# The first context block of a cross-attention is split inside the setup block instead of behind its border

### What does this kernel compute?

```python
def _L0_xattn_ref(x, context, Wq, Wk, Wv, Wo, bo):
    q = (x @ Wq).reshape(b, n, h, d).transpose(0, 2, 1, 3)
    k = (context @ Wk).reshape(b, -1, h, d).transpose(0, 2, 1, 3)
    v = (context @ Wv).reshape(b, -1, h, d).transpose(0, 2, 1, 3)
    sim = jnp.einsum('bhid,bhjd->bhij', q, k) * scale
    attn = jax.nn.softmax(sim, axis=-1)
    out = jnp.einsum('bhij,bhjd->bhid', attn, v)
    out = out.transpose(0, 2, 1, 3).reshape(b, n, h * d)
    return out @ Wo + bo
...
x = x + _L0_xattn_ref(_layernorm(x, axis=-1), ctx_768, ...)   # x: 512 x 512, ctx_768: 8192 x 384
x = x + _L0_attn_ref(...)
x = x + _L0_ffn_ref(...)
```

### What does the change do?

The first context block gets a tile of its own, `ctxT0`, that is allocated ahead of the setup. In the setup's block ScalarE makes its high part behind the high parts of `wk`, and GpSimd makes its low part. The loop of the keys stage does this for blocks 1 to 15 only. Even blocks use `ctxT0`, odd ones `ctxT1`, and the two semaphores that count high and low parts are allocated ahead of both stages.

```diff
--- before.py
+++ after.py
@@ -155,6 +155,8 @@
             pool.wait_ge(ident_zero, 1)
             pool.affine_select(out=t.ident[:], in_=t.ident[:], compare_op=ALU.not_equal, fill=1.0, base=0,
                                pattern=[[-1, P]], channel_multiplier=1).then_inc(ident_ready, 1)
+            pool.wait_ge(t.ctx_hi, 1)
+            pool.tensor_tensor(t.ctxT[:, 1], t.ctx_raw[:, 0], f32(t.ctxT[:, 0]), ALU.subtract).then_inc(t.ctx_lo, 1)
 
         @block.vector
         def _(dve):
@@ -207,6 +209,8 @@
             act.wait_ge(wk_loaded, 16)
             for c in range(CT):
                 act.activation(t.wk[:, 0, c, :], wk_raw[:, c, :], ACT.Copy).then_inc(w_hi, 1)
+            act.wait_ge(t.ctx_loaded[0], 16)
+            act.activation(t.ctxT[:, 0], t.ctx_raw[:, 0], ACT.Copy).then_inc(t.ctx_hi, 1)
             for g in range(G):
                 act.wait_ge(q_full, g + 1)
                 act.activation(t.q[:, 0, g, :], psQ[:, g % 2, :], ACT.Copy).then_inc(q_hi, 1)
@@ -251,13 +255,12 @@
     with ExitStack() as ctx:
         sb = lambda name, shape, dt=F32: ctx.enter_context(nc.sbuf_tensor(name, shape, dt))
         sem = lambda name: passing(nc, t, name)
-        ctxT = sb("ctxT", [P, 2, 2, CT, SB], F32R)
+        ctxT, ctx_hi, ctx_lo = (t.ctxT, sb("ctxT1", [P, 2, CT, SB], F32R)), t.ctx_hi, t.ctx_lo
         k_hi = sb("k_hi1", [P, 3, SB], F32R)
         k_out = sb("k_out", [P, KEY_SLOTS, SB])
         v_out = sb("v_out", [P, 2, G, KT, P])
         work = ctx.enter_context(nc.psum_tensor("work", [P, WORK_BANKS, 512], F32))
         sc = ctx.enter_context(nc.psum_tensor("sc1", [P, 2, 2, SB], F32))
-        ctx_hi, ctx_lo = sem("ctx_hi"), sem("ctx_lo")
         work_full, work_free, k_hi_done = sem("work_full"), sem("work_free"), sem("k_hi1_done")
         sc_full, sc_free = sem("sc1_full"), sem("sc1_free")
         JOBS = 2 * G
@@ -290,9 +293,9 @@
 
         @block.gpsimd
         def _(pool):
-            for j in range(NSB):
+            for j in range(1, NSB):
                 pool.wait_ge(ctx_hi, j + 1)
-                pool.tensor_tensor(ctxT[:, j % 2, 1], t.ctx_raw[:, j % 2], f32(ctxT[:, j % 2, 0]), ALU.subtract)\
+                pool.tensor_tensor(ctxT[j % 2][:, 1], t.ctx_raw[:, j % 2], f32(ctxT[j % 2][:, 0]), ALU.subtract)\
                     .then_inc(ctx_lo, 1)
 
         @block.vector
@@ -310,9 +313,8 @@
                 act.wait_ge(t.ctx_loaded[j % 2], 16 * (j // 2 + 1))
                 if j >= 2:
                     act.wait_ge(work_full, (j - 1) * JOBS)
-                act.activation(ctxT[:, j % 2, 0], t.ctx_raw[:, j % 2], ACT.Copy).then_inc(ctx_hi, 1)
-
-            context_hi(0)
+                act.activation(ctxT[j % 2][:, 0], t.ctx_raw[:, j % 2], ACT.Copy).then_inc(ctx_hi, 1)
+
             for j in range(NSB):
                 for g in range(G):
                     pair, w = j * G + g, key_job(j, g)
@@ -343,7 +345,7 @@
                     pe.wait_ge(ctx_lo, j + 1)
                 for i, (a, b) in enumerate(TERMS):
                     for c in range(CT):
-                        mm = pe.matmul(work[:, w % WORK_BANKS, :], t.wk[:, a, c, g * P:(g + 1) * P], ctxT[:, j % 2, b, c, :],
+                        mm = pe.matmul(work[:, w % WORK_BANKS, :], t.wk[:, a, c, g * P:(g + 1) * P], ctxT[j % 2][:, b, c, :],
                                        start=(i == 0 and c == 0), stop=(i == 2 and c == CT - 1))
                 mm.then_inc(work_full, 1)
 
@@ -354,7 +356,7 @@
                     pe.wait_ge(work_free, w - WORK_BANKS + 1)
                 for i, (a, b) in enumerate(TERMS):
                     for c in range(CT):
-                        mm = pe.matmul(work[:, w % WORK_BANKS, :], ctxT[:, j % 2, a, c, kt * P:(kt + 1) * P],
+                        mm = pe.matmul(work[:, w % WORK_BANKS, :], ctxT[j % 2][:, a, c, kt * P:(kt + 1) * P],
                                        t.wv[:, b, c, half * 512:(half + 1) * 512],
                                        start=(i == 0 and c == 0), stop=(i == 2 and c == CT - 1))
                 mm.then_inc(work_full, 1)
@@ -1662,6 +1664,8 @@
                 t.wk = sb("wk", [P, 2, CT, INNER], F32R)
                 t.wv = sb("wv", [P, 2, CT, INNER], F32R)
                 t.ctx_raw = sb("ctx_raw", [P, 2, CT, SB])
+                t.ctxT = sb("ctxT0", [P, 2, CT, SB], F32R)
+                t.ctx_hi, t.ctx_lo = passing(nc, t, "ctx_hi"), passing(nc, t, "ctx_lo")
                 attention_setup(nc, t, dram)
                 keys_and_maxima(nc, t)
                 nc.clear_and_free_semaphores(t.passing)
```

### Where does the old version spend its time?

How to read it: one execution, slowest core, us unless ns; L and a number is a source line. 1 busy time by engine, 2 the same in 40 slices (tenths; PEclk the granted TensorE clock), 3 DMA queues, 4 the chain that set the end, 5 groups by cost and what they waited for, 6 DMA issues and landing times. The chain is left out here.

```text
span 2511.8 us, 33435 instructions
## 1 busy us (share of the span) xinstructions
PE 2386.3 (95%) x13256; PEld 1512.5 (60%) x13256; DVE 1904.8 (76%) x2473; ACT 1026.3 (41%) x1443; POOL 149.3 (6%) x112
## 2 busy tenths in 40 slices
PE   5999999999998899999999999999998999989897
PEld 4666666666665444444444444444456888877676
DVE  3778878788888888888888888888874876663566
ACT  3333332333332555555555555555542333323322
POOL 0100100100100300000000000000002000005100
PEclk9999999999999899999999999999999999999898
DMA  3223323323332322223322222232221000042100
GB/s 130 90 107 109 105 105 109 105 105 109 105 108 90 127 85 84 85 75 85 85 85 78 85 84 85 72 87 78 85 67 43 1 1 1 1 139 101 47 1 17
DMA packets 109452, 198.54 MB, mean 79 GB/s; under 512 B 11761, under 2 KB 24049, under 8 KB 109297
## 3 DMA queue, kind: packets, MB, share of 16 engines
q1 hardware_dynamic: 109296, 196.40, 24.0%
HBM read 119.56 MB, written 76.81 MB: 78 GB/s over the span
## 5 line engine op out<-in xcount | busy, mean ns | idle before, releaser
L514 DVE TENSOR_TENSOR sums<-sums,probs 128x1024 f32<-128x1024 f32 x496 | 610.5, 1231 | 165.4 <-ACT probs L553 157.4
L305 DVE TENSOR_REDUCE maxima<-sc 128x2 f32<-128x1024 f32 x512 | 603.1, 1220 | 161.0 <-PE sc L372 161.0
L553 ACT ACTIVATE probs<-sc 128x1024 f32<-128x1024 f32 x512 | 512.5, 1022 | 459.2 <-PE sc L581 459.1
L593 PE MATMUL po<-probs,v 128*64 128x512 f32 x2048 | 496.7, 606 | 0.0
L578 PE MATMUL sc<-q,k_hi 64*128 64x512 f32 x2048 | 433.6, 420 | 18.8 <-DVE k_lo L488 18.8
L578 PEld LDWEIGHTS sc<-q,k_hi 64*128 64x128 f32 x2048 | 193.4, 185 | 259.8 <-issue 97.4
L346 PE MATMUL work<-ctxT,wk 128*128 128x512 f32 x1152 | 301.0, 406 | 8.2 <-POOL ctxT L295 8.2
L357 PE MATMUL work<-wv,ctxT 128*128 128x512 f32 x1152 | 300.2, 405 | 0.0
L593 PEld LDWEIGHTS po<-probs,v 128*64 128x64 f32 x2048 | 124.5, 136 | 242.9 <-issue 168.9
L346 PEld LDWEIGHTS work<-ctxT,wk 128*128 128x128 f32 x1152 | 207.5, 189 | 94.2 <-issue 46.2
L357 PEld LDWEIGHTS work<-wv,ctxT 128*128 128x128 f32 x1152 | 207.3, 189 | 85.8 <-issue 46.5
(11 more groups left out here) (234 smaller groups left out, 2307.8 us busy)
## 6 DMA issues: line engine op xcount, KB each, us to landing
keys<-k_out SPq DMA_DIRECT2D x128, 256.0 KB, 2.0
values<-v_out SPq DMA_DIRECT2D x32, 1024.0 KB, 4.3
k_raw<-keys SPq DMA_DIRECT2D x128, 256.0 KB, 2.8
v<-values SPq DMA_DIRECT2D x128, 256.0 KB, 2.6
ctx_raw<-in_ctx SPq DMA_DIRECT2D x16, 768.0 KB, 4.8
w_raw<-in_L_attn_w SPq DMA_DIRECT2D x8, 1024.0 KB, 14.3
w_chunk<-in_L_ffn_w_gate SPq DMA_DIRECT2D x16, 176.0 KB, 2.7
quantised_gate<-w_chunk SPq DMA_DIRECT2D x16, 176.0 KB, 1.8
```

The costliest lines, as they stand in the source:

```text
L305: dve.tensor_reduce(t.maxima[:, j, qt, :, g], sc[:, m % 2], AX.X, ALU.max).then_inc(sc_free, 1)
L514: dve.tensor_tensor(s, s, probs[:, i % PS], ALU.add).then_inc(sum_dve, 1)
L553: act.activation(probs[:, i % PS], sc[:, i % 2], ACT.Exp, scale=SCALE).then_inc(p_done, 1)
L593: mm = pe.matmul(po[heads_of(h), g % 2, :], v[:, pair % VS, kt, heads_of(h)], probs[:, i % PS, h, :], start=(n == 0), stop=(n == PER - 1))
```

### What were the times without the change?

| | before |
|---|---|
| median of 3 runs | 2513.21 us (2512.03 to 2516.26) |
| the profiled execution's own time | 2513.55 us |
| its span in the profile | 2511.8 us |
| TensorE (PE) matmul busy | 2386.3 us, 95% |
| VectorE (DVE) busy | 1904.8 us, 76% |
| ScalarE (ACT) busy | 1026.3 us, 41% |
| GpSimd (POOL) busy | 149.3 us, 6% |
| mean granted TensorE clock | 0.981 |

### What did the forecast say?

TensorE was taken as the engine everything waits for at the start of the keys stage; 4.9 us of earlier start plus 2.8 us of clock gave a 7.7 us gain and 2505.5 us, range 2503.8 to 2508.9 us.

### Did it help?

The kernel needs nearly the same time, 0.25% less.

| | before | after |
|---|---|---|
| median | 2513.09 us (15 runs, 2511.65 to 2516.80) | 2506.99 us (15 runs, 2504.96 to 2509.96) |
| ratio | | 0.9975, 95% interval 0.9968 to 0.9982 |
| the profiled execution's own time | 2513.55 us | 2509.89 us |
| its span | 2511.8 us | 2508.2 us |
| mean granted TensorE clock | 0.981 | 0.981 |

The changed kernel is faster by 6.1 us by the medians, and by 4.5 to 8.0 us by the interval (0.0018 and 0.0032 of 2513.09 us). The execution that was profiled after the change is one of its longer ones, 2.9 us above its median, so the two spans differ by 3.6 us only. The traces are therefore compared first at the place of the change.

The account below looks back on a forecast made before the run.

Parts of the forecast that it names:

- both outcomes of the clock: After the border before the keys stage: TensorE's clock holds 2.4 GHz, time 2505.5 us, or falls, time 2508.3 us.
- the one thought the likelier: TensorE's clock holds 2.4 GHz through the shortened gap before the keys stage, 6 in 10, time 2505.5 us.
- the chain behind the border sets TensorE's start: At the keys stage's start, rounding (1.48 us) and subtraction (3.42 us) delay TensorE; removing them moves all later work forward.
- The idle time: TensorE's gap before the first keys job shrinks from 8.16 to 3.3 us, a shift of 4.9 us.
- the work fits into the setup and delays nobody: In the setup, ScalarE's 4.13 us gap takes the 1.48 us rounding, and idle GpSimd takes the 3.42 us subtraction.
- The step that failed: At the border before the keys stage, a 3.3 us gap probably keeps TensorE at 2.4 GHz, 6 in 10.
- the clock term: The first keys and values jobs, 4.21 and 3.25 us, return to 2.34 us each at 2.4 GHz: 2.8 us gained.
- the slow stretch comes from TensorE's idle time: The clock fell some 4 us into TensorE's idle gap, so the first two jobs took 4.21 and 3.25 us.
- The size of the term when the clock holds: In the first keys and values jobs, 1.87 + 0.91 = 2.8 us gained if TensorE keeps 2.4 GHz.
- the other case, with the fall: TensorE's clock falls at the border before the keys stage anyway: gain only 4.9 us, time 2508.3 us.
- The feared loss by a fall of the clock at a later place: Clock drops in the shorter gap and at a later border, costing over 4.9 us; near 2515 us at worst; slower 0.02.

### Why the prediction held in its time and missed in one step

The main cause of the measured gain is that TensorE starts the stage 5.0 us earlier. Its idle time at the border was 8.16 us and is 3.16 us, because the first block's rounding and subtraction no longer stand between the border and the first keys job. With the rounding alone moved, 1.48 us of work, the idle time went down by 1.46 us. The rest comes from the clock: how much depends on the execution. The medians went from 2513.09 to 2506.99 us. The time fell into the predicted range of 2503.8 to 2508.9 us because the range held both outcomes of the clock (2505.5 us where it holds and 2508.3 us where it falls), so the time says nothing for the one thought the likelier.

- That the chain behind the border sets TensorE's start, and that all later work moves with it: right up to the next stage. The second keys job came 6.58 us earlier, and the next stage, 756 us later, still began 6.5 us earlier. Further on the clock took a part of it away, as told below.
- The idle time, put at 3.3 us and a gain of 4.9 us: right, 3.16 us and 5.0 us. TensorE started 0.32 us behind VectorE's end, where 0.4 us was taken.
- That the work fits into the setup and delays nobody: right. The rounding took 1.47 us in a gap of ScalarE. GpSimd's subtraction took 4.29 us, not 3.42 us, but it ended 20 us before anybody needed it.
- The step that failed: "A gap of 3.3 us ends before the point at which the clock fell, so it probably holds 2.4 GHz." It took the one place where the trace of before showed the fall, 4.1 us behind the last matmul, for a fixed distance that a shorter gap stays clear of. In the first trace of the changed kernel TensorE had been at work again for 0.93 us when the clock fell, at 51.06 us; being back at work did not prevent it. In a second trace of the same kernel, with the same 3.16 us of idle time, it did not fall at all, and with the rounding alone moved it fell 5.0 us behind the last matmul. The moment moves from execution to execution, so the clock term is not one number of 2.8 us. Against the 7.09 us of before it was 1.3 us in the first trace (5.77 us from keys job to keys job) and 2.9 us in the second (4.18 us).
- That the slow stretch comes from TensorE's idle time, and not from the border as such: shown for the long wait of the kernel before, with one trace on each side. With 36 matmuls of no use over nearly the whole of it, and the border and the chain of rounding and subtraction left as they were, the clock held, the first two keys jobs stood 4.09 us apart instead of 7.09 us, and the kernel took 2510.62 us against 2512.64 us; nine of its ten executions were faster than all 26 of the kernel before. For the gap of 3.16 us it is not shown. With 14 such matmuls in it the clock held and the two jobs stood 4.18 us apart, but they did so as well in one of the two traces with the gap left empty.
- The size of the term when the clock holds, 2.8 us: 2.9 us. The most likely time was put at 2505.5 us and the other case, with the fall, at 2508.3 us. The measured median of 2506.99 us lies between the two, and the runs reach from 2504.96 to 2509.96 us.
- The feared loss by a fall of the clock at a later place: it happens, though not as a loss beyond the gain. In the first trace of the changed kernel, 3.0 of 6.6 us were gone at the end. One such place is at 2132 us, where matmul groups of 1.16 and 1.06 us took 1.82 and 1.91 us and 1.6 us of the lead went. The second trace kept its lead: its second keys job came 7.5 us earlier than before, and its span is 7.9 us shorter. Whether the change makes such falls likelier or rarer stays open; two traces of the changed kernel can't tell.

TensorE: Matmul & The Clock Gate, Part 1 (the HAM clock gate), in the Trainium skill says that the window over which the clock's monitor looks is free-running and does not start anew with the kernel, so that the place of a change of clock varies from run to run. The traces agree: one kernel with one gap of 3.16 us showed a fall at 51.06 us in one execution and none in the other. By that rule the failed step would have been a chance and no more.

How many executions of the changed kernel keep the clock in the gap was not measured. Single falls show in the profiled executions alone; of the others only the mean granted clock is on record, to 0.001, which is about 5 us at 1.2 GHz and more than the 3.4 us in question. The medians of 2505.76 us for the changed kernel and 2505.78 us for its filled version show no gain of filling the gap. Its runs lie closer together (2505.48 to 2507.21 us against 2505.58 to 2511.02 us), but with 8 and 7 runs this is a hint and no proof.

### What carries over to other kernels?

Look for the first item of a pipelined loop: blocks 1 to 15 were split under the work of the block before, only block 0 stood in the open, and an input that is loaded long before a border can be prepared on the engines that idle ahead of it. Price an idle stretch of TensorE in two parts: its length, which comes back one for one, and the slow stretch behind it, which in one trace is a single draw. Where such a fall decides the forecast, give both outcomes a chance instead of measuring the gap against the place where one trace showed it.

### What was not expected of the hardware?

The clock can fall while TensorE is at work. It fell 0.93 us after the restart in the changed kernel, and was back 3.4 us later; before, it fell 4.1 us into the gap and was back 6.2 us after the restart. Nor does it take a long gap: at 2133 us, in the first trace of the changed kernel, it fell behind idle times of 0.20 and 0.69 us only, and in the kernel before it held behind the same two.

GpSimd's subtraction took 4.29 us in the setup and 3.42 us behind the border. In the setup it started at 25.28 us beside VectorE's last low part of `wk`, in the trace of the changed kernel:

```profile
22.73 3.49 DVE L188 TENSOR_TENSOR wk<-wk_raw,wk 128x1024 fp32r<-128x1024 f32 x3
```

This group ends at 26.22 us, 0.94 us behind GpSimd's start, and 3.42 + 0.94 = 4.36 us is close to the 4.29 us; VectorE's own three instructions kept their 3.49 us. Beside VectorE's reductions of scores, later on, the same subtraction took 3.49 us. SBUF — State Buffer (Who interferes with whom) in the Trainium skill says that GpSimd and a VectorE instruction with two inputs in SBUF take a port pair in turn, and that the later one waits for the whole of the other. The lengths agree with that; no run here took VectorE's work away to show it.
